# Writing out the first eight steps of two coupled recurrences on every engine

**Profiler page.** How to read it: one execution, slowest core, us unless ns; L and a number is a source line. 1 busy time by engine, 2 the same in 40 slices (tenths; PEclk the granted TensorE clock), 3 DMA queues, 4 the chain that set the end, 5 groups by cost and what they waited for, 6 DMA issues and landing times.

```text
span 545.5 us, 7313 instructions
## 1 busy us (share of the span) xinstructions
PE 523.2 (96%) x2151; PEld 355.1 (65%) x2151; DVE 470.7 (86%) x782; ACT 312.9 (57%) x504; POOL 323.7 (59%) x315
## 2 busy tenths in 40 slices
PE   5889879999999999999999999999999999999987
PEld 2455556676776675776766666766667766756674
DVE  6579489899899899899899898998998998998565
ACT  1454355665665665666666566656655656654452
POOL 6777847566676575676676676676666763521000
PEclk9999979999999999999999999999999999999998
DMA  5422563365564553663752853854644745402100
GB/s 115 53 52 47 142 113 84 102 125 87 123 115 87 140 106 66 139 108 63 160 107 54 157 99 72 155 91 121 119 91 106 111 97 108 58 2 78 40 0 1
DMA packets 126626, 50.37 MB, mean 92 GB/s; under 512 B 94678, under 2 KB 116567, under 8 KB 126604
## 3 DMA queue, kind: packets, MB, share of 16 engines
q1 hardware_dynamic: 119948, 36.47, 29.2%
q0 software_dynamic: 6656, 13.64, 17.3%
HBM read 38.97 MB, written 11.12 MB: 92 GB/s over the span
## 4 chain that ended last, share of the span: by engine, by line
PE 29%; DVE 28%; issue 15%; ACT 10%; DMA 8%; POOL 8%; DVEq 0%; SPq 0%; ACTq 0%
POOL rows L356 7%; DMA score_all<-score_dram 5%; DVE ah L724 4%; DVE keep L711 4%; DVE ps_au L720 4%; ACT ah_hi L459 3%; ACT h_hi L494 3%; DVE h L682 3%; DVE n_pre L652 3%; DMA score_dram<-score 2%; PE ps_x L905 2%; ACT n L474 2%; DVE h_lo L699 2%; PE ps_au L778 1%; PE ps_au L777 1%
## 5 line engine op out<-in xcount | busy, mean ns | idle before, releaser
L356 POOL DMA_INDIRECT rows<-recent_emb,idx_now x200 | 198.4, 992 | 48.5 <-issue 38.9
L381 POOL TENSOR_TENSOR x_lo<-x_t,x_hi 128x512 fp32r<-128x512 f32 x42 | 54.3, 1294 | 71.2 <-ACT x_hi L423 71.2
L389 POOL TENSOR_TENSOR hc<-h,cand_t 128x512 f32<-128x512 f32 x45 | 58.8, 1307 | 50.9 <-DVE h_lo L699 49.6
L455 ACT ACTIVATE r<-ps_r,bias_r 128x512 f32<-128x512 f32 x50 | 34.4, 689 | 40.8 <-PE ps_r L873 33.5
L459 ACT ACTIVATE ah_hi<-ah 128x512 fp32r<-128x512 f32 x44 | 27.8, 632 | 49.9 <-DVE ah L724 49.9
L699 DVE TENSOR_TENSOR h_lo<-h,h_hi 128x512 fp32r<-128x512 f32 x50 | 34.6, 692 | 15.7 <-ACT h_hi L494 15.6
L494 ACT ACTIVATE h_hi<-h 128x512 fp32r<-128x512 f32 x50 | 31.6, 631 | 25.8 <-DVE h L682 25.6
L905 PE MATMUL ps_x<-rh,w 128*128 128x512 f32 x90 | 45.9, 592 | 0.0
L500 ACT ACTIVATE hhat<-ps_x,sm 128x512 f32<-128x512 f32 x45 | 31.1, 690 | 21.1 <-PE ps_x L905 20.5
L644 DVE SCALAR_TENSOR_TENSOR rhn<-ps_nh,sm,r 128x512 f32<-128x512 f32 x50 | 37.1, 743 | 6.9 <-PE ps_nh L841 4.9
L474 ACT ACTIVATE n<-n_pre,sm 128x512 f32<-128x512 f32 x50 | 36.1, 721 | 11.7 <-DVE n_pre L652 11.7
(11 more groups left out here) (242 smaller groups left out, 1415.9 us busy)
## 6 DMA issues: line engine op xcount, KB each, us to landing
score_all<-score_dram SPq DMA_DIRECT2D x50, 256.0 KB, 4.1
x_dram<-rows SPq DMA_DIRECT2D x42, 256.0 KB
x_square<-x_dram SPq DMA_DIRECT2D x168, 64.0 KB, 2.4
rows<-recent_emb,idx_now POOLq DMA_INDIRECT x200, 3.7
w<-weights SPq DMA_DIRECT2D x1, 512.0 KB, 4.1
w<-weights SPq DMA_DIRECT2D x1, 256.0 KB, 3.9
score_dram<-score SPq DMA_DIRECT2D x13, 8.0 KB
w<-weights SPq DMA_DIRECT2D x1, 192.0 KB, 2.9
```

Of the source, the lines that this page charges most:

```text
L356: nc.gpsimd.indirect_dma_start(rows[:, k % RING, c, :], None, recent_emb, bass.IndirectOffsetOnAxis(ap=idx_now[:, (k // AHEAD) % 2, k % AH ...
L381: nc.gpsimd.tensor_tensor(x_lo[:, k % 2, :], x_t[:, k % 2, :], x_hi[:, k % 2, :].bitcast(fp32), ALU.subtract).then_inc(x_lo_ready, 1)
L389: nc.gpsimd.tensor_tensor(hc[:, k % G, :], h[:, k % RING, :], cand_t[:], ALU.mult).then_inc(hc_ready, 1)
```

**Old kernel.**

| what | before |
|---|---|
| time, median of 3 runs | 547.98 us (547.17 to 548.4) |
| the profiled execution: its own time / its span in the profile | 547.34 us / 545.5 us |
| TensorE busy | 523.2 us (96%), 2151 matmuls |
| VectorE busy | 470.7 us (86%), 782 instructions |
| ScalarE busy | 312.9 us (57%), 504 instructions |
| GpSimd busy | 323.7 us (59%), 315 instructions |

**Task.**

```python
r_e = vmap(lambda tab, ids: tab[ids], in_axes=(0, 1))(recent_emb, recent_features)   # 50 x 512 x 128
def gru_step(h, x):
    gi = x @ gru_W_ih.T + gru_b_ih
    gh = h @ gru_W_hh.T + gru_b_hh
    r = sigmoid(i_r + h_r); z = sigmoid(i_z + h_z); n = tanh(i_n + r * h_n)
    return (1 - z) * n + z * h
hs = scan(gru_step, zeros, r_e)
unit = concatenate([hs, cand_t, hs - cand_t, hs * cand_t], axis=-1)
a = prelu(unit @ att_W1 + att_b1)            # 512 -> 32
a = prelu(a @ att_W2 + att_b2)               # 32 -> 32
att = sigmoid(a @ att_W3 + att_b3)           # one score per row and step
def aug_step(h, (x, s)):
    r = sigmoid([x, h] @ aug_Wr + aug_br);  u = s * sigmoid([x, h] @ aug_Wu + aug_bu)
    h_hat = tanh([r * h, x] @ aug_Wh + aug_bh)
    return (1 - u) * h + u * h_hat
h_final = scan(aug_step, zeros, (hs, att))
# dense net with two batch norms over [user, candidate, h_final]
```

**Change tried.** The first eight steps are written out, engine by engine, in an order of their own, and the loop begins at step 8 in place of 7. x0 is used whole: TensorE turns it, ScalarE and VectorE copy its two halves into `hhat`, and three whole fp32 matmuls read it, with no split into high and low parts. The products with the zero state are left out: the gates of step 0 take the input alone, h0 is `sigmoid(-(...)) * n`, and the first state of the second recurrence is `u * h_hat`, without reset gate, keep term or any product with its zero state; the memsets of those states are gone. The attention of states 0 to 3 stands inside step 4, its four products are made on VectorE between step 3 and step 4, the candidate of the second recurrence for state 0 is computed in step 3, and the other parts of kernel steps 5 to 7 are ordered one by one. On SyncE the first scores are written and spread ahead of the store of x8. GpSimd takes the first twelve steps' indices straight from `idx_all`. TensorE runs four filler matmuls (`spend`) at the start, where it ran six. Helper functions named in the diff (`reset_gate`, `state_rest`, ...) hold one operation each of the old step functions, with its waits; steps 8 and later call them in the old order. The core of the diff:

```diff
-FIRST = LAG + 2
+FIRST = LAG + 3
...
+            spread_scores(0)
             for t in range(TURNED - AHEAD, T + LAG):
                 if TURNED <= t + AHEAD < T:
                     store_x(t + AHEAD)
-                if t % G == 0:
+                if t % G == 0 and t > G:
...
+            pool.wait_ge(idx_ready, 1)
+            for k in range(AHEAD):
+                gather(0, k)
+            pool.wait_ge(idx_ready, 3)
+            gather(0, AHEAD)
+            gather_fixed(1, cand_emb)
+            for k in range(AHEAD + 1, RING):
+                gather(0, k)
+            pool.wait_ge(h_ready, AHEAD)
+            for k in range(RING, FIRST + AHEAD - 1):
+                gather(0, k)
+            gather(0, FIRST + AHEAD - 1, range(0, 2))
+            split_x(0, FIRST)
+            gather(0, FIRST + AHEAD - 1, range(2, 3))
+            pool.wait_ge(att1_done, 1)
+            product(0, LAG + 1)
+            gather(0, FIRST + AHEAD - 1, range(3, NC))
+            place_indices(0, FIRST + AHEAD)
+            pool.wait_ge(idx_copied, 1)
...
+            act.wait_ge(x0_turned, 1)
+            nc.scalar.activation(hhat[:, LEFT], ps_x[:, LEFT], ACT.Copy).then_inc(x0_left, 1)
+            act.wait_ge(small_loaded, 16)
+            act.wait_ge(bias_ready, 5)
+            reset_gate(0, 0)
+            act.wait_ge(z_done, 1)
+            nc.scalar.activation(z[:], ps_z[:], ACT.Sigmoid, bias=bias_nz[:], scale=-1.0).then_inc(z_ready, 1)
+            candidate(0, 0)
+            split_x(0, 1)
+            reset_gate(0, 1)
+            split_x(0, 2)
+            update_gate(0, 1)
+            candidate(0, 1)
+            round_h(0, 0)
+            round_h(0, 1)
+            reset_gate(0, 2)
+            split_x(0, 3)
+            update_gate(0, 2)
+            candidate(0, 2)
+            split_x(0, 4)
+            round_h(0, 2)
+            reset_gate(0, 3)
+            update_gate(0, 3)
+            candidate(0, 3)
+            aug_candidate(0, LAG, ps_a)
+            act.wait_ge(fix_turned, 1)
+            nc.scalar.activation(cand_t[:], ps_att[:], ACT.Copy).then_inc(fix_copied, 1)
+            round_h(0, 3)
+            reset_gate(0, 4)
+            candidate(0, 4)
+            split_x(0, 5)
+            update_gate(0, 4)
+            negative_parts(0)
+            round_h(0, 4)
+            split_x(0, 6)
+            make_score(0)
+            reset_gate(0, 5)
+            update_gate(0, 5)
+            candidate(0, 5)
+            split_x(0, 7)
+            round_h(0, 5)
+            aug_update(0, 5)
+            reset_gate(0, 6)
+            round_ah(0, 6)
+            update_gate(0, 6)
+            candidate(0, 6)
+            aug_reset(0, 6)
+            aug_update(0, 6)
+            round_h(0, 6)
+            aug_candidate(0, 6, ps_x)
+            reset_gate(0, 7)
+            split_x(0, 8)
+            update_gate(0, 7)
+            round_ah(0, 7)
+            candidate(0, 7)
+            aug_reset(0, 7)
+            aug_update(0, 7)
+            round_h(0, 7)
+            aug_candidate(0, 7, ps_x)
...
+            dve.wait_ge(x0_turned, 2)
+            nc.vector.tensor_copy(hhat[:, RIGHT], ps_att[:, RIGHT]).then_inc(x0_right, 1)
+            dve.wait_ge(r_ready, 1)
+            dve.wait_ge(nx_done, 1)
+            nc.vector.scalar_tensor_tensor(out=n_pre[:], in0=r[:], scalar=col(HH_N), in1=ps_nx[:],
+                                           op0=ALU.mult, op1=ALU.add).then_inc(n_pre_ready, 1)
+            dve.wait_ge(z_ready, 1)
+            dve.wait_ge(n_ready, 1)
+            nc.vector.tensor_tensor(h[:, 0, :], z[:], n[:], ALU.mult).then_inc(h_ready, 1)
+            split_x(0, 1)
+            dve.wait_ge(att_loaded, 16 * (1 + 2 * G))
+            nc.vector.tensor_tensor(w1_hs[:], w1[:, 0, :], w1[:, 2, :], ALU.add)
+            for j in range(G):
+                last = nc.vector.tensor_tensor(w1_c[:, j, :], w1[:, 1, :], w1[:, 2, :], ALU.subtract)
+            last.then_inc(att_w_ready, 1)
+            reset_term(0, 1)
+            new_sum(0, 1)
+            split_x(0, 2)
+            old_share(0, 1)
+            new_share(0, 1)
+            state(0, 1)
+            state_rest(0, 0)
+            split_x(0, 3)
+            reset_term(0, 2)
+            new_sum(0, 2)
+            old_share(0, 2)
+            new_share(0, 2)
+            state(0, 2)
+            state_rest(0, 1)
+            split_x(0, 4)
+            state_rest(0, 2)
+            reset_term(0, 3)
+            new_sum(0, 3)
+            old_share(0, 3)
+            new_share(0, 3)
+            state(0, 3)
+            dve.wait_ge(fix_copied, 1)
+            for k in (2, 1, 0):
+                product(0, k)
+            reset_term(0, 4)
+            product(0, 3)
+            new_sum(0, 4)
+            dve.wait_ge(cand_done, 1)
+            nc.vector.tensor_scalar(att_c[:], ps_au[:], col(ATT_B1), None, ALU.add).then_inc(att_c_ready, 1)
+            dve.wait_ge(att_c_ready, 1)
+            first_sum(0)
+            first_output(0)
+            split_x(0, 5)
+            old_share(0, 4)
+            new_share(0, 4)
+            state(0, 4)
+            second_output(0)
+            state_rest(0, 3)
+            state_rest(0, 4)
+            product(0, 4)
+            split_x(0, 6)
+            reset_term(0, 5)
+            new_sum(0, 5)
+            old_share(0, 5)
+            new_share(0, 5)
+            state(0, 5)
+            split_x(0, 7)
+            state_rest(0, 5)
+            scale(0, 5)
+            dve.wait_ge(su_ready, 1)
+            dve.wait_ge(hhat_ready, 1)
+            nc.vector.tensor_tensor(ah[:, 0, :], ps_au[:], hhat[:], ALU.mult).then_inc(ah_ready, 1)
+            reset_term(0, 6)
+            new_sum(0, 6)
+            aug_state_rest(0, 6)
+            old_share(0, 6)
+            new_share(0, 6)
+            state(0, 6)
+            aug_reset_term(0, 6)
+            scale(0, 6)
+            state_rest(0, 6)
+            aug_keep(0, 6)
+            aug_take(0, 6)
+            turn_x(0, 8)
+            reset_term(0, 7)
+            aug_state(0, 6)
+            new_sum(0, 7)
+            old_share(0, 7)
+            aug_state_rest(0, 7)
+            new_share(0, 7)
+            state(0, 7)
+            aug_reset_term(0, 7)
+            scale(0, 7)
+            state_rest(0, 7)
+            aug_keep(0, 7)
+            turn_x(0, 9)
+            aug_take(0, 7)
+            product(0, 5)
+            aug_state(0, 7)
...
+            def reset_input(i, k, start=True):
 
                 t = RING * i + k
-                s = t - LAG
+                pe.wait_ge(x_lo_ready, t)
+                if start:
+                    pe.wait_ge(r_ready, t)
+                return exact(ps_r, W_IR, x_hi[:, k % 2, :], x_lo[:, k % 2, :], start, not start)
...
+            def aug_reset_state(i, k):
+                s = RING * i + k - LAG
+                pe.wait_ge(ah_hi_ready, s)
                 mm(ps_a[:], w_hi[:, W_ARH, :], ah_hi[:], start=False, stop=False)
                 mm(ps_a[:], w_lo[:, W_ARH, :], ah_hi[:], start=False, stop=False)
-                count(pe, ah_lo_ready, s)
+                pe.wait_ge(ah_lo_ready, s)
                 mm(ps_a[:], w_hi[:, W_ARH, :], ah_lo[:], start=False, stop=True).then_inc(ar_done, 1)
...
+            def attention_states(i, k):
+                count(pe, score_ready, group(i, k))
+                for j in range(G):
+                    mm(ps_att[A * j:A * (j + 1), :], w1_hs[:], h[:, (k - k % G + j) % RING, :], start=True, stop=False)
+            def attention_products(i, k):
+                pe.wait_ge(hc_ready, RING * i + k + 1)
+                for j in range(G):
+                    last = mm(ps_att[A * j:A * (j + 1), :], w1[:, 3, :], hc[:, j, :], start=False, stop=True)
+                last.then_inc(att1_done, 1)
...
+            def turn_x(k):
+                pe.wait_ge(gathered[k], 16 * NC)
+                if k == 1:
+                    pe.wait_ge(x0_left, 1)
+                else:
+                    pe.wait_ge(x_lo_ready, k - 1)
+                turn(rows[:, k], ps_x, x_turned)
+            def reset_whole(k):
+                pe.wait_ge(h_ready, k)
+                if k == 1:
+                    pe.wait_ge(r_ready, 1)
+                return mm(ps_r[:], w[:, W_HR, :], h[:, k - 1, :], start=k == 1, stop=k > 1)
+            def new_whole(k):
+                pe.wait_ge(h_ready, k)
+                count(pe, rhn_ready, k - 1)
+                mm(ps_nh[:], w[:, W_HN, :], h[:, k - 1, :], start=True, stop=True).then_inc(nh_done, 1)
+            def update_whole(k):
+                pe.wait_ge(h_ready, k)
+                if k == 1:
+                    pe.wait_ge(z_ready, 1)
+                return mm(ps_z[:], w[:, W_HZ, :], h[:, k - 1, :], start=k == 1, stop=k > 1)
...
+            pe.wait_ge(w_loaded, 16)
+            pe.wait_ge(gru_zeroed, 1)
+            spend(3)
+            pe.wait_ge(identity_step, 2)
+            pe.wait_ge(gathered[0], 16 * NC)
```

(181 more changed lines are left out.)

456 lines of the change are left out of this document (184 added, 272 removed).

**After the run.** New time over old: 0.9714, so faster.

The kernel after takes 532.01 us (median of 4 runs, 531.93 to 532.64), the kernel before beside it 547.81 us. The ratio is 0.9714, with a 95% interval of 0.9698 to 0.9731: 15.8 us less by the medians. The profiled execution of after has a span of 530.1 us, against 545.5 us before, so the two traces differ by 15.4 us, which is to be found in them.

A forecast was written before the change was run, and what follows sets the result against it. The prediction took TensorE to bound the kernel from about 80 us on; gains ahead of that, 6.8 + 3.0 + 1.0 = 10.8 us, taken from 548.0 gave 537.2 us, range 532.5 to 542.5.

The forecast's parts named there:

- a wait for the first scores: TensorE at 65 to 75 us: scores queued on SyncE behind the store of x8; putting them first saves 3 us.
- this hole: TensorE at 65 to 75 us, busy 1.47 + 3.76 us at clock 0.89 and 0.50; expected to close whole.
- The earlier attention: Attention mixed into step 4, estimated to bring the first scores 3 to 5 us earlier, beyond their place on SyncE.
- hole and clock together: TensorE at 65 to 75 us: 3.2 us of full-speed work in 10, so 6.8 us lost and to be gained.
- the next two terms: Leaving out the second recurrence's zero state, 3.0 us, and unsplit x0 net of attention in step 4, 1.0 us.
- the matmul at 72.28 us: On TensorE, taken as where the second recurrence takes its first real state.
- The zero state: Behind the hole on TensorE: nine split matmuls (9 x 0.24) and one whole one (0.9) left out, 3 us.
- x0 unsplit and attention in step 4: Opening steps: recurrence starts perhaps 2 us earlier, attention lengthens step 4 by about as much; counted 1 us.
- The statement that x8 arrives in time: x8's gathers run as before and still arrive before step 8 needs them; no time counted.
- its three terms: Hole on TensorE 6.8 us, zero state left out 3.0 us, unsplit x0 net of attention 1.0 us; sum 10.8 us.
- from about 80 us on nothing changes: Saturated TensorE stretch, 149.91 us busy of 150 between 100 and 250 us: only its start moves, no change inside.

**Why the prediction was right in kind and 5 us short.**

**The main cause: the second recurrence waited for its first scores, and TensorE with it.** The prediction put the time in which TensorE stood nearly idle, 65 to 75 us, down to a wait for the first scores, which stood in SyncE's queue behind the store of x8. The traces show it: in the old one VectorE waits 4.91 us for them; in the new one they are written at 53.16 in place of 60.67 us, VectorE does not wait, and the step that held this hole is 7.20 in place of 15.80 us long, 8.6 of the 15.4 us between the two spans. Two runs confirm it from both sides. The changed kernel with the store of x8 put back ahead of the scores took 538.87 in place of 532.01 us, with a wait of 6.33 us for the scores; the old kernel with the scores moved ahead of the store, and nothing else, took 542.57 in place of 548.46 us. So a third or more of the whole gain is one transfer's place in a queue. The earlier attention, which the prediction counted at another 3 to 5 us for these scores, had them ready 4.4 us earlier (the end of their sigmoid at 53.13 in place of 57.52 us). It is worth that only with the new place in the queue: with the store of x8 put back they were written at 59.18 us, 1.5 us earlier than in the old kernel.

**The idle time was dearer than its length.** After 3.53 us in which TensorE waited, the old kernel's windows show a granted clock of 0.50, which is 1.2 of 2.4 GHz, between 70 and 75 us. The changed kernel stays at 1.00 there. The old kernel with only the scores moved does too, with a wait of 1.73 us left. The prediction counted hole and clock together as 6.8 us of lost work; what the traces leave for them is 7.3 us, the 11.2 us up to state 9 less the 1.7 and 2.2 us of the next two terms. The Trainium skill, page "TensorE: Matmul & The Clock Gate", section "What's actually happening", says that the low clock is the default and that activity releases it; the trace agrees in both directions, 1.00 before the wait, 0.50 behind it, 0.93 between 75 and 80 us.

One reading of the prediction was off without harm to its sum: it took the matmul at 72.28 us for the first that reads a real state of the second recurrence. That one starts at 69.82 us and reads the state's high part; the one at 72.28 us reads its low part.

**The zero state: counted 3.0 us, measured 2.2 us.** The prediction priced nine split matmuls and one whole one at their full TensorE time. With that much work put back into the changed kernel, the step that holds it grew by 2.2 us and the time by 2.3 us (1.4 by the ratios to the old kernel): 0.7 us of the 2.9 went into short waits for the first recurrence that TensorE had behind it anyway. What is removed from an almost full engine is worth its length less the waits that take its place.

**x0 unsplit and attention in step 4: counted 1 us net, measured about 1.7 us.** State 0 comes 1.76 us earlier, and not because x0 does: TensorE turns it at 12.38 us in the old kernel and at 12.51 us in the new one. Attention inside step 4 makes that step 2.6 us longer (9.76 in place of 7.14 us) and the next one 3.0 us shorter, and state 5 is again 1.74 us earlier. That state 0's start is carried on was seen with two filler matmuls put ahead of the first products of x0: state 0 came 0.7 us later, all of it was still there at state 5, and 0.8 us came on top when VectorE had to wait for x8. The statement that x8 arrives in time was right for the changed kernel: its last square was issued at 63.4 us, landed 3.8 us later, at 67.2 us, and was used from 68.5 us on.

The whole gain was 15.8 us, 5.0 us more than the prediction's sum of 10.8 us. Up to state 9 the traces differ by 11.2 us in all. That the sum comes within half a microsecond of this is partly luck: its three terms were 0.5 us short, 0.8 us too large and 0.7 us short. The other 5.0 - 0.4 = 4.6 us lie where it counted nothing: 3.3 us between states 9 and 49, 0.9 us behind the last state, and 0.4 us by which the medians differ more than the profiled executions.

**The step that failed: that from about 80 us on nothing changes.** The prediction took the saturated stretch as the same in both kernels and counted 0 us for it, since TensorE was busy 149.91 of 150 us between 100 and 250 us. The runs show 3.3 us there. That was wrong in two ways. First, the diff does change it: in the new steady step of ScalarE the sigmoid of the scores stands ahead of the split of the next x, where it stood behind it. The text of the change, written ahead of the prediction, says the order was kept, which was a misreading of the diff. Second, the stretch was not evenly full. The window from 100 to 250 us was, nearly; the one from 250 to 400 us had 148.94 us busy before and 149.90 us after. The scores go through DRAM in every fourth step, and in the old kernel VectorE waited for them in 5 of the 10 rounds between 100 and 490 us, 0.9 us at the most. The steps to states 18, 22, 30, 38, 42 and 46 were 0.1 to 0.9 us longer for it, and 3.3 us were lost between states 9 and 49. Both kernels settle it: the changed one with this one exchange undone took 535.12 in place of 532.01 us and had the waits back (2.7 us in 5 times), the old one with this one exchange made took 545.0 beside 548.46 us and had none. The loop's start at step 8 in place of 7 has no part in it, since it stayed as it was in both.

**What stays open.** Moving the write of the scores 0.5 us earlier removed waits of up to 0.9 us, more than the move itself. The rest is in how long the transfers took. Each round sends four, one per state, and VectorE waits for the first. In the old kernel the first landed between 3.1 and 4.2 us after its issue, and behind the first round, in which it was issued earlier in the step, the lengthened steps are those in which it took 3.3 us or more: 4.2, 4.0, 3.9, 3.6, 3.4 and 3.3 us go with 0.9, 0.7, 0.6, 0.35, 0.2 and 0.1 us more. In the new kernel it landed in 3.1 to 3.4 us in every round, and in the old one with the exchange alone in 3.1 to 3.5 us. So the earlier issue also met a faster way. That the transfers met less other traffic would fit with it, but no run took that traffic away.

The stretch behind the last state is 0.9 us shorter after the change. There the old kernel shows a granted clock of 0.81 and 0.85 over ten microseconds in the dense net, and the new one 1.00 in the same part (0.87 in its last five). The old kernel with only the scores' sigmoid moved shows 1.00 as well, the one with only the first scores moved 0.90 and 0.76. The program alone does not decide it: of that last kernel's four executions two had a mean granted clock of 1.00 and spans of 539.1 and 539.8 us, and two 0.996 and 0.997 and spans of 540.8 and 540.9 us. So these 0.9 us can't be put down to the change, and what decides between the two ways the runs do not show.

**What to carry to other kernels.**

In a queue that works in order, a transfer that is ready waits for whatever stands before it: look up what the entry ahead of each urgent transfer is waiting for. Moving one line was worth 5.9 us here, and attention that had the data ready 4.4 us earlier brought their write forward by only 1.5 us until it was moved. When a rewrite says "the same steps in a new form", compare the order of every engine's operations in the loop too; an exchange of two operations of 0.6 us ahead of a round trip through DRAM was worth 3 us in 40 steps here. And before a stretch is called saturated, compare the lengths of its repeated steps: equal steps that differ by 0.1 to 0.9 us show waits that the busy share of one part of the stretch, 149.91 of 150 us, did not.

**What the runs showed of the hardware.**

A broadcast from DRAM to 128 partitions of 256 KB took between 3.1 and 7.6 us to land between 100 and 470 us of one execution of the old kernel. Most of that spread is the transfer's place among the four that are issued together, 0.4 us apart: the first of the four took 3.1 to 4.2 us, the last 5.3 to 7.6 us. For a wait it is the spread of the first that counts, 1.1 us, and it was enough: the slack that sufficed in half of the rounds was missing in the other half (a wait in 5 of 10). On this, the Trainium skill, page "DMA: Bandwidth & Descriptors", section "Latency and other measured facts", says that the latency of the memory grows with its load; no run here varied the load alone, so the spread neither confirms nor contradicts it.

Two filler matmuls, 1.7 us of work placed in front of TensorE's first products of x0, delayed these by 1.2 us against the turn of x0, since the copies that the products wait for ran meanwhile.
